# First experts: sums of the first half twelve tiles later, GpSimd's roots further up; last product rows copied SBUF to SBUF and awaited in the recurrence

## The chip, the cores and the metric

The kernel runs on one core of a Trainium2 chip. The metric is the device time of one execution in microseconds (us), as the median of several runs.

## What is computed

A decoder with two layers over x, 128 batches of 64 tokens with 128 channels. Six steps follow each other, each as `x = layernorm(x + step(x))`. Cut to what matters here:

```python
x = LN(x + self_attention(x))                # 16 heads, causal
x = LN(x + cross_attention(x, ctx))
x = LN(x + top2_experts(x))                  # the first experts
x = LN(x + memory(x))                        # an update per batch and time step, below
x = LN(x + gelu_mix(x, ctx))
x = LN(x + top1_experts(x))                  # the second experts

# top2_experts: 8 experts, each token goes to two
scores = x @ Wg.T; w, idx = top_k(scores, 2); w = softmax(w)
out = sum_e gate[e] * (silu(x @ W1[e].T) * (x @ W2[e].T)) @ W3[e].T

# memory: k = phi(rms(x) @ Wk.T), v = rms(x) @ Wv.T
def step(M, k_t, v_t):
    surprise = norm(v_t - k_t @ M)
    M = M + eta * surprise * outer(k_t, v_t)
    return (M - mean(M)) / sqrt(var(M) + 1e-5)
```

## The kernel before, in words

Each stage is a block of its own: every engine runs its own program, with semaphores between them, and at the end of a block all engines meet. A second small block, in which SyncE clears the stage's semaphores (L156 to L161), lies between two stages. A tile is 128 tokens. The order on each engine is written out by hand: a function `step(i)` is run for a rising tile number, and in it each part works on tile i plus or minus a constant.

**The first experts** (`run_experts`, with `top2` true). Before it, the tokens have been copied to HBM in the order of their experts (`tokens_by_expert`). There are 144 sorted tiles, of which the first 72 (`MID`) hold the first half of the tokens. For each tile SyncE loads `x` (four tiles at a time, L1047), TensorE turns it and multiplies (L1111, L1119, L1128), ScalarE copies and applies SiLU, VectorE makes `h` (L1247) and scales the result into `y_all` (L1264). GpSimd then stores every tile by an indirect DMA to `expert_outputs` (L1089); its program begins with 64 indirect DMAs that scatter the second half of the tokens (L838), so its stores begin late.

When all 72 tiles of the first half are stored, each token's two results can be gathered and summed. That is done while the second half's tiles run: SyncE, from tile `START - 4` on, waits for the 72 stores and then fetches groups of four token tiles (`fetch`, L1035); VectorE from tile `START` on adds them (`add`, L1192 and L1194), takes statistics (`spread`, L1208), and the variance (`moments`, L1215 and L1220) at START + 4 of each eight; GpSimd takes the inverse root (`root`, L1080); VectorE forms the shift (`shifts`, L1226) at START + 11 of each eight, waiting for the root; ScalarE normalizes (`norm`, L1144) and SyncE stores (`keep`, L1039). `START` is 72 + 24 = 96. A wait in any of these stands in the same program as the tiles' own work: SyncE's wait for the 72 stores has the loads of `x` behind it, VectorE's wait for the roots has the next tiles' `h` behind it. GpSimd takes two roots after its stores of tiles START + 5, + 13, + 21 and + 29. After tile 143 SyncE waits for the other 72 stores (`stored[1]`), and the second half's eight groups go through the same steps (the tail).

**The memory's products** (`memory_products`) make, for each tile of two batches, a row of 195 numbers per token (three Gram products of 65 columns); VectorE writes it to `row` (L1513, L1515). The recurrence wants one batch per partition, with the batch's 64 rows of 195 behind each other in the free dimension (`room`, which is the space of the later expert weights, so the profile calls it `ffn_weights`). So SyncE stores four tiles at a time to HBM (`memory_rows`, L1359) and loads them back as eight partitions of 12,480 numbers (L1364). At the block's end SyncE waits for all of these (L1375).

**The recurrence** (`memory_recurrence`) runs 64 steps of small operations on VectorE, ScalarE and GpSimd. Its first instruction on VectorE is L1646, on ScalarE L1604.

Of the kernel before, what the change touches and what calls it, by code (L numbers as in the profile page):

```python
# [16 lines left out]
P = 128  # L17
B, S, D = 128, 64, 128
NT = B * S // P
# [932 lines left out]
def run_experts(nc, f, k, xs, ys, x_out):  # L952
# [3 lines left out]
    MID = kind.ALL // 2  # L956
    START = MID + (24 if top2 else 8)
    w_up, w_down, b_up, b_down, expert_of, x_all, gate = f.w_up, f.w_down, f.b_up, f.b_down, f.expert_of, f.x_all, f.gate
# [21 lines left out]
    with ExitStack() as ctx:  # L980
# [92 lines left out]
        @block.gpsimd  # L1073
        def _(pool):

            def root(g):
                pool.wait_ge(var_ready, g + 1)
                if g >= 4:
                    pool.wait_ge(shift_ready, g - 3)
                pool.tensor_tensor(rstd[:, g % 4, :], ve[:, g % 4, :], k["half"][:, :], ALU.pow).then_inc(rstd_ready, 1)  # L1080

            pool.iota(spare[:, :], pattern=[[P, kind.ALL]], base=0, channel_multiplier=1, allow_small_or_imprecise_dtypes=True).then_inc(numbered, 1)
            pool.wait_ge(numbered, 1)
            pool.tensor_scalar(spare[:, :], spare[:, :], float(K * B * S + 1), None, ALU.add).then_inc(numbered, 1)
            for n in range(K * HALF):
                f.scatter(pool, xs, 1, n)
            for t in range(kind.ALL):
                pool.wait_ge(y_copied, t + 1)
                pool.indirect_dma_start(ys, bass.IndirectOffsetOnAxis(ap=ids[:, t:t + 1], axis=0), y_all[:, t, :], None)\  # L1089
                    .then_inc(stored[t // MID], 16)  # L1090
                u, part = (t - START) // 8, (t - START) % 8
                if t >= START and part == 5 and u < 4:
                    root(2 * u)
                    root(2 * u + 1)
            for g in range(N_G // 2, N_G):
                root(g)
# [205 lines left out]

def memory_products(nc, stage, k, x_in, w_all, w_norm, eta, rows_out, room, k_all, v_all, qt_all, eta_col):

# [8 lines left out]
    with ExitStack() as ctx:  # L1313
        mk = Maker(nc, ctx, stage)
        sb, ps, sem = mk.sb, mk.ps, mk.sem
        eta_neg = sb("eta_neg", [P, 1])
        x = sb("x", [P, 2, 4, D])
        sq = sb("sq", [P, D])
# [26 lines left out]
        batch_v = rows_out.rearrange("(g b t) r -> g b (t r)", b=8, t=S)  # L1345
        rows_back = sem("rows_back")
        passed_pe = sem("passed_pe")
# [4 lines left out]
        def _(sp):  # L1352
            def step(i):
                t = i + -1
                if t.exists() and t.c % 4 == 3:
                    n, slot, uses = four(t)
                    sp.wait_ge(row_ready, t.count())
                    sp.wait_ge(row_copied, t.count())
                    sp.dma_start(rows_v[n], row[:, slot, :, :]).then_inc(stored[slot], 16)  # L1359
                t = i + -5  # L1360
                if t.exists() and t.c % 4 == 3:
                    n, slot, uses = four(t)
# [3 lines left out]
                if t.exists() and t.c % 4 == 0:  # L1366
# [3 lines left out]
                    sp.dma_start(x[:, slot, :, :], x_v[n]).then_inc(loaded[slot], 16)  # L1370
            for c in range(-11, NT + 5):
                step(kind(0, c))
            for s in stored:
                sp.wait_ge(s, 16 * NT // 8)
            sp.wait_ge(rows_back, 16 * NT // 4)  # L1375

# [81 lines left out]
        def _(act):  # L1458
# [29 lines left out]
            act.wait_ge(eta_ready, 5)  # L1488
            skewed(act, step, 3, 0, kind)

        @block.vector
# [72 lines left out]

def memory_recurrence(nc, stage, k, room, coef, offset):

    with ExitStack() as ctx:
# [34 lines left out]
        @block.scalar  # L1602
        def _(act):
            act.activation(v_len[:, :], flat[:, VV + 1:VV + 1 + (S - 1) * (ROW + 1) + 1:ROW + 1], ACT.Sqrt).then_inc(squares, 1)  # L1604
            act.wait_ge(squares, 1)
# [24 lines left out]
        def _(dve):  # L1630
# [13 lines left out]
            lengths_v = flat[:, VV + 1:VV + 1 + (S - 1) * (ROW + 1) + 1:ROW + 1]  # L1644
            diagonal = flat[:, PP + 1:PP + 1 + (S - 1) * (ROW + 1) + 1:ROW + 1]
            m = put(ts(p_n[:, :], pp, -1.0 / N_MEM, None, ALU.mult))  # L1646
            put(ts(sv2[:, 1:S + 1], sv, 2.0, None, ALU.mult))
# [411 lines left out]
def build(nc, a, out):  # L2059
# [3 lines left out]
    with ExitStack() as ctx:  # L2063
# [11 lines left out]
        with ExitStack() as ffn_ctx:  # L2075
            f = Experts(nc, ffn_ctx, "ffn0", {"weights": a["pack_ffn0"]}, True, (part["gate0"], None), *dynamic[0])
            with ExitStack() as cross_ctx:
# [8 lines left out]
                attention(nc, "cross", k, x1, x1_biased, a["ctx_turned"], mask, attn["cross"], None, None, f, xs[0])  # L2086
            run_experts(nc, f, k, xs[0], ys[0], x1)
        rows = nc.dram_tensor("memory_rows", (B * S, ROW), F32, kind="Internal").ap()
        with ExitStack() as ffn_ctx:
            f = Experts(nc, ffn_ctx, "ffn1", {"weights": a["pack_ffn1"], "b2": a["L1_ffn_b2"]}, False, (part["gate1"], part["b_gate1"]), *dynamic[1])  # L2090
            with ExitStack() as mem_ctx:
                mm = Maker(nc, mem_ctx, "mem_state")
                coef, offset, eta = mm.sb("coef", [P, S]), mm.sb("offset", [P, 1]), mm.sb("eta", [P, 1])
                k_all, v_all, qt_all = mm.sb("k_all", [P, NT, F]), mm.sb("v_all", [P, NT, D]), mm.sb("qt_all", [P, NT, P])
                memory_products(nc, "products", k, x1, part["w_all"], part["w_norm"], part["eta"], rows, f.weights, k_all, v_all, qt_all, eta[:, :])
                memory_recurrence(nc, "recur", k, f.weights, coef, offset[:, :])
                memory_and_mixer(nc, "mixer", k, x1, flat(a["ctx_1024"]), k_all, v_all, qt_all, eta[:, :], part["w_out_t"], coef, offset[:, :], f, xs[1])
# [60 lines left out]
```

## Time and profile before

| | us |
|---|---|
| median of 3 runs | 1910.16 (1908.21 to 1913.42) |
| the profiled execution, its time | 1911.16 |
| its span, first to last instruction | 1909.4 |
| first experts, from VectorE's first sum to the last store of `x` | 907.4 to 1036.9 |
| products | 1044.0 to 1240.9 |
| recurrence | 1243.2 to 1467.0 |

The profile gives the span of one execution, with times counted from its first instruction. "Idle" stands before an instruction whose engine waited, with the engine or DMA that released it. PE is TensorE, DVE VectorE, ACT ScalarE, POOL GpSimd, SP SyncE; SPq rows are DMAs as SyncE issues them, and their length is that of issuing. The DMA share of a stretch puts a packet's whole time where the packet starts, so a value above 1 means that packets started there which ran on after it.

### The profile page before, as it was taken

How to read it: one execution, taken by the hardware profiler on the slowest of the kernel's cores; microseconds unless marked ns; L12 is line 12 of the kernel's file. 1: busy time of each engine (PE TensorE's matmuls, PEld its weight loads, DVE VectorE, ACT ScalarE, POOL GpSimd, SP SyncE). 2: the span in 40 equal slices, each digit the busy share in tenths (PEclk: the TensorE clock that was granted, in tenths of full speed). 3: DMA queues.
4: the chain of work that ended last, by engine and by line, in shares of the span. 5: the costliest groups of instructions: out<-in, count | busy, mean ns of one | idle time of the engine just before them, and what ended most of it. 6: DMA issues, size and time to landing. Idle time of an engine off the chain costs nothing. (4 is left out here: it accounts for less than half of the span.)

```text
span 1909.4 us, 59731 instructions
## 1 busy us (share of the span) xinstructions
PE 1317.5 (69%) x18142; PEld 1072.6 (56%) x18196; DVE 1314.9 (69%) x4812; ACT 1104.9 (58%) x3182; POOL 1036.1 (54%) x1500
## 2 busy tenths in 40 slices
PE   6999995988878846996690999600001787849990
PEld 4677763666656636996580677400001665639990
DVE  5999995677788764542565666488886577755575
ACT  4777773677766735774472555354444565636674
POOL 2777775333326775777772344225542453867663
PEclk9999998899999978998795999855555898979995
DMA  2444442311112222333454254400000421323344
GB/s 75 106 114 106 114 115 77 107 51 50 50 42 69 79 63 73 95 91 92 126 144 146 66 111 89 82 1 1 0 1 17 149 79 51 84 70 86 89 116 118
DMA packets 201497, 152.38 MB, mean 80 GB/s; under 512 B 20482, under 2 KB 188802, under 8 KB 200962
## 3 DMA queue, kind: packets, MB, share of 16 engines
q1 hardware_dynamic: 188034, 123.13, 24.3%
q0 software_dynamic: 13312, 27.49, 4.4%
q8 instruction: 65, 1.06, 0.2%
q14 instruction: 86, 0.70, 0.1%
HBM read 76.54 MB, written 65.54 MB: 74 GB/s over the span
## 5 line engine op out<-in xcount | busy, mean ns | idle before, releaser
L1119 PE MATMUL ffn_run_up_ps<-ffn_run_xt,ffn_run_w_now 128*128 128x128 f32 x1792 | 248.3, 283 | 49.4 <-DVE ffn_run_h L1247 19.8
L1089 POOL DMA_INDIRECT expert_outputs<-ffn_run_y_all,ffn_run_ids x224 | 219.3, 979 | 86.8 <-issue 45.5
L1119 PEld LDWEIGHTS ffn_run_up_ps<-ffn_run_xt,ffn_run_w_now 128*128 128x128 f32 x1792 | 223.8, 196 | 61.2 <-ACT ffn_run_xt L1155 33.0
L838 POOL DMA_INDIRECT tokens_by_expert<-ffn_x_all,ffn_dest x192 | 190.7, 993 | 53.4 <-issue 49.1
L392 POOL TENSOR_TENSOR cross_k_ex<-cross_kt,k_pack 128x256 f32<-128x256 f32 x128 | 76.7, 621 | 193.0 <-ACT cross_kt L591 192.9
L1128 PE MATMUL ffn_run_y_ps<-ffn_weights,ffn_run_h 128*128 x1216 | 173.6, 277 | 0.9 <-DVE ffn_run_y_all L1264 0.5
L1599 POOL TENSOR_TENSOR recur_parts<-ffn_weights,recur_cv 128x62 f32<-128x62 f32 (+30 forms) x62 | 93.4, 1507 | 146.0 <-DVE recur_cv L1676 146.0
L1843 PE MATMUL mixer_m_ps<-mixer_mine,mem_state_coef 128*64 128x64 f32 x4 | 0.5, 334 | 246.4 <-DVE mixer_off_in L1980 246.4
L1128 PEld LDWEIGHTS ffn_run_y_ps<-ffn_weights,ffn_run_h 128*128 128x128 f32 x1216 | 154.9, 193 | 1.3 <-issue 1.3
L1156 ACT COPY ffn_run_w_now<-ffn_weights 128x512 f32 x224 | 139.4, 622 | 0.0
L1843 PEld LDWEIGHTS mixer_m_ps<-mixer_mine,mem_state_coef 128*64 128x64 f32 x4 | 0.3, 204 | 246.5 <-DVE mixer_ones L1978 246.5
L1247 DVE TENSOR_TENSOR ffn_run_h<-ffn_run_up_ps,ffn_run_act 128x256 f32<-128x256 f32 x144 | 61.0, 424 | 101.5 <-ACT ffn_run_act L1163 86.4
L392 POOL TENSOR_TENSOR self_k_ex<-self_kt,k_pack 128x256 f32<-128x256 f32 x128 | 75.8, 614 | 95.9 <-ACT self_kt L591 95.8
L1822 POOL TENSOR_TENSOR mixer_rstd<-mixer_ve,k_pack 128x1 f32<-128x1 f32 x128 | 69.0, 553 | 85.4 <-DVE mixer_ve L2006 85.4
L1155 ACT COPY ffn_run_xt<-ffn_run_xt_ps 128x128 f32<-128x128 f32 x224 | 58.2, 260 | 83.4 <-PE ffn_run_xt_ps L1111 60.9
L585 ACT COPY self_prob_t<-self_pt_ps_ps 128x512 f32<-128x512 f32 x128 | 68.8, 589 | 52.0 <-PE self_pt_ps_ps L515 52.0
L1401 PE MATMUL products_idle_ps<-k_causal,k_ident_bf 128*128 128x512 bf16 x170 | 63.6, 395 | 44.1 <-DVE products_own_batch L1502 44.1
L1253 DVE TENSOR_TENSOR ffn_run_sums<-ffn_run_up_ps,ffn_weights 128x512 f32<-128x512 f32 x80 | 55.2, 690 | 48.5 <-PE ffn_run_up_ps L1119 42.5
L1111 PE MATMUL ffn_run_xt_ps<-k_pack,ffn_run_x 128*128 128x128 f32 x224 | 62.7, 282 | 36.1 <-DMA ffn_run_x<-tokens_by_expert 35.4
L1144 ACT ACTIVATE ffn_run_out<-ffn_run_r,ffn_run_shift,ffn_run_rstd 128x128 f32<-128x128 f32 x128 | 53.4, 483 | 58.6 <-DVE ffn_run_shift L1226 58.6
L683 DVE TENSOR_REDUCE cross_top<-cross_s_ps_ps 128x16 f32<-128x1024 f32 x64 | 77.6, 1213 | 11.2 <-PE cross_s_ps_ps L480 11.2
L683 DVE TENSOR_REDUCE self_top<-self_s_ps_ps 128x16 f32<-128x1024 f32 x64 | 77.6, 1213 | 10.9 <-PE self_s_ps_ps L484 10.6
(329 smaller groups left out, 4553.0 us busy)
## 6 DMA issues: line engine op xcount, KB each, us to landing
ffn_run_x<-tokens_by_expert SPq DMA_DIRECT2D x56, 260.0 KB, 3.0
tokens_by_expert<-fill_zeros SPq DMA_DIRECT2D x32, 292.5 KB, 2.8
ffn_run_yg<-expert_outputs SPq DMA_DIRECT2D x16, 512.0 KB, 4.6
memory_rows<-products_row SPq DMA_DIRECT2D x16, 390.0 KB, 4.5
ffn_weights<-memory_rows SPq DMA_DIRECT2D x16, 390.0 KB
tokens_by_expert<-fill_zeros SPq DMA_DIRECT2D x32, 162.5 KB, 2.6
ffn_weights<-in_pack_ffn SPq DMA_DIRECT2D x1, 4112.0 KB, 14.1
self_turned<-in_x_turned SPq DMA_DIRECT2D x64, 64.0 KB, 1.8
```

The source lines that it names most:

```text
L392: pool.tensor_tensor(k_ex[:, t.slot(2), b, :, :], kt[:, t.slot(2), b * S:(b + 1) * S].unsqueeze(1).to_broadcast([P, 4, S]), k["head_mask4" ...
L585: act.copy(prob_t[:, 4 * h:4 * h + 4, :], pt_ps[h][:, :, :]).then_inc(pt_copied, 1)
L683: dve.tensor_reduce(top[:, t.slot(2), :].rearrange("p (q h) -> p q h", q=4), s_ps, AX, ALU.max).then_inc(top_ready, 1)
L838: pool.indirect_dma_start(xs[h], bass.IndirectOffsetOnAxis(ap=self.dest[:, r, t:t + 1], axis=0), self.x_all[:, t, :], None)\
L1089: pool.indirect_dma_start(ys, bass.IndirectOffsetOnAxis(ap=ids[:, t:t + 1], axis=0), y_all[:, t, :], None)\
L1111: nc.tensor.transpose(xt_ps[t.slot(2)][:, 0:P], x[:, slot, t.c % 4, 0:D], k["ident"][:, :]).then_inc(x_turned, 1)
L1119: mm = nc.tensor.matmul(up_ps[t.slot(2)][:, c * P:(c + 1) * P], w_now[:, t.slot(2), c * P:(c + 1) * P], xt[:, t.slot(2), :], start=True, s ...
L1128: mm = nc.tensor.matmul(y_ps[t.slot(2)][:, 0:D], h[:, t.slot(4), c, :], w_down[:, bass.ds(e_now, 1), c, :], start=(c == 0), stop=(c == FC ...
L1156: act.copy(w_now[:, t.slot(2), :], w_up[:, bass.ds(e_ahead, 1), :].rearrange("p a n -> p (a n)")).then_inc(w_taken, 1)
L1401: nc.tensor.matmul(idle_ps[:, :], k["ident_bf"][:, :], k["causal"][:, :, :], start=True, stop=True)
L1599: pool.tensor_tensor(parts[:, (t + 1) % 2, 0:rest * n].rearrange("p (a b) -> p a b", b=n), g[:, later(t), KK + 1:KK + 1 + n], cv[:, t % 2, ...
L1822: pool.tensor_tensor(rstd[n][:, s2, :], ve[n][:, s2, :], k["half"][:, 0:1], ALU.pow).then_inc(rstd_ready[n], 1)
```

## The change

In the first experts `START` becomes 72 + 36 = 108, so all steps of the sums move twelve tiles back in the programs of SyncE, VectorE and ScalarE. GpSimd's pairs of roots no longer follow from START by eight: they come after the stores of tiles 91, 104, 117 and 130 (before: 101, 109, 117, 125). In the second experts nothing moves.

In the products the first 15 groups of four tiles still go by HBM. Each of the last four tiles is copied by two DMAs straight from `row` to its two partitions of `room`, as soon as its row is ready. The block no longer waits for what comes back: the semaphore `rows_back` lives outside, and VectorE and ScalarE wait for it at the head of the recurrence. The loads back are issued one step earlier in SyncE's program. ScalarE runs one square root on a spare column (`warm`) after its last tile.

```diff
-    START = MID + (24 if top2 else 8)
+    START = MID + (36 if top2 else 8)
+    ROOTS, APART = (START - 17, 13) if top2 else (START + 5, 8)
...
-                u, part = (t - START) // 8, (t - START) % 8
-                if t >= START and part == 5 and u < 4:
+                u, part = (t - ROOTS) // APART, (t - ROOTS) % APART
+                if t >= ROOTS and part == 0 and u < 4:
                     root(2 * u)
                     root(2 * u + 1)
...
                 t = i + -1
-                if t.exists() and t.c % 4 == 3:
+                if t.exists() and t.c >= NT - 4:
+                    n, slot, uses = four(t)
+                    sp.wait_ge(row_ready, t.count())
+                    sp.wait_ge(row_copied, t.count())
+                    for b in range(2):
+                        sp.dma_start(room[2 * t.n + b:2 * t.n + b + 1, 0:S * ROW], row[b * S:(b + 1) * S, slot, t.c % 4, :]).then_inc(rows_back, 16)
+                elif t.exists() and t.c % 4 == 3:
...
-                t = i + -5
-                if t.exists() and t.c % 4 == 3:
+                t = i + -4
+                if t.exists() and t.c % 4 == 3 and t.c < NT - 4:
...
-            for s in stored:
-                sp.wait_ge(s, 16 * NT // 8)
-            sp.wait_ge(rows_back, 16 * NT // 4)
+            for n, s in enumerate(stored):
+                sp.wait_ge(s, 16 * (NT // 8 - n))
...
             skewed(act, step, 3, 0, kind)
+            act.activation(warm[:, :], k["half"][:, 0:1], ACT.Sqrt, scale=-1.0)
...
+ROWS_BACK = 16 * (NT // 4 - 1 + 8)
...
         def _(act):
+            act.wait_ge(rows_back, ROWS_BACK)
             act.activation(v_len[:, :], flat[:, VV + 1:VV + 1 + (S - 1) * (ROW + 1) + 1:ROW + 1], ACT.Sqrt).then_inc(squares, 1)
...
+            dve.wait_ge(rows_back, ROWS_BACK)
             m = put(ts(p_n[:, :], pp, -1.0 / N_MEM, None, ALU.mult))
```

How the instructions stand now. First GpSimd's program in the first experts, before (a row is a line of the kernel, the operation with output and inputs, its size, and how many in a row):

```order
L1089 DMA expert_outputs<-ffn_run_y_all,ffn_run_ids 34817x128 x102
L1080 TENSOR_TENSOR ffn_run_rstd<-ffn_run_ve,k_pack 128x4 x2
L1089 DMA expert_outputs<-ffn_run_y_all,ffn_run_ids 34817x128 x8
...
L1089 DMA expert_outputs<-ffn_run_y_all,ffn_run_ids 34817x128 x18
L1080 TENSOR_TENSOR ffn_run_rstd<-ffn_run_ve,k_pack 128x4 x8
```

and with the change (all lines of this function are one further down):

```order
L1090 DMA expert_outputs<-ffn_run_y_all,ffn_run_ids 34817x128 x92
L1081 TENSOR_TENSOR ffn_run_rstd<-ffn_run_ve,k_pack 128x4 x2
L1090 DMA expert_outputs<-ffn_run_y_all,ffn_run_ids 34817x128 x13
L1081 TENSOR_TENSOR ffn_run_rstd<-ffn_run_ve,k_pack 128x4 x2
L1090 DMA expert_outputs<-ffn_run_y_all,ffn_run_ids 34817x128 x13
...
L1081 TENSOR_TENSOR ffn_run_rstd<-ffn_run_ve,k_pack 128x4 x8
```

The number of stores and of roots is the same, 144 and 16; only the places of the roots differ.

SyncE's program at the end of the first experts, before, from the load of tile 132 on:

```order
L1047 DMA ffn_run_x<-tokens_by_expert 128x4x130 x2
L1039 DMA x<-ffn_run_out 128x4x128 x2
L1047 DMA ffn_run_x<-tokens_by_expert 128x4x130
L1039 DMA x<-ffn_run_out 128x4x128 x2
L1035 DMA ffn_run_yg<-expert_outputs 128x4x256 x4
L1039 DMA x<-ffn_run_out 128x4x128
L1035 DMA ffn_run_yg<-expert_outputs 128x4x256
```

and with the change:

```order
L1048 DMA ffn_run_x<-tokens_by_expert 128x4x130
L1040 DMA x<-ffn_run_out 128x4x128 x4
L1036 DMA ffn_run_yg<-expert_outputs 128x4x256
L1040 DMA x<-ffn_run_out 128x4x128
L1036 DMA ffn_run_yg<-expert_outputs 128x4x256
L1040 DMA x<-ffn_run_out 128x4x128
L1036 DMA ffn_run_yg<-expert_outputs 128x4x256 x2
```

Two stores of `x` that stood before the wait for the other 72 tiles now stand between the tail's first fetches.

SyncE's program at the end of the products, before:

```order
L1359 DMA memory_rows<-products_row 128x4x195
L1364 DMA ffn_weights<-memory_rows 8x12480
L1359 DMA memory_rows<-products_row 128x4x195
L1364 DMA ffn_weights<-memory_rows 8x12480 x2
L1313 UNCONDITIONAL_BRANCH
```

and with the change:

```order
L1371 DMA ffn_weights<-memory_rows 8x12480
L1366 DMA memory_rows<-products_row 128x4x195
L1361 DMA ffn_weights<-products_row 1x64x195 x6
L1371 DMA ffn_weights<-memory_rows 8x12480
L1361 DMA ffn_weights<-products_row 1x64x195 x2
L1314 UNCONDITIONAL_BRANCH
```

The load back of group 14 (tiles 56 to 59) now stands behind the copies of tiles 60 to 62 and ahead of those of tile 63; the store and the load back of group 15 are gone.

## Rows read from the trace of the kernel before

**Rows 1.** The page's busy time of each engine
```profile
PE 1317.5 (69%) x18142; PEld 1072.6 (56%) x18196; DVE 1314.9 (69%) x4812; ACT 1104.9 (58%) x3182; POOL 1036.1 (54%) x1500
```

**Rows 2.** TensorE's waits from 811 to 1004 us: total, times, longest
```profile
PE ffn_run_up_ps L1119 <- DVE ffn_run_h L1247: 19.8, 4, 19.2
PE ffn_run_up_ps L1119 <- ACT ffn_run_w_now L1156: 16.1, 1, 16.1
```

**Rows 3.** Timeline of VectorE and SyncE around the first sums: start, length, instruction
```profile
869.09 0.34 DVE L1264 TENSOR_SCALAR ffn_run_y_all<-ffn_run_y_ps,ffn_run_gates 128x128 f32<-128x128 f32 x1
...
887.59 0.34 DVE L1264 TENSOR_SCALAR ffn_run_y_all<-ffn_run_y_ps,ffn_run_gates 128x128 f32<-128x128 f32 x1
...
903.20 0.97 SPq L1035 DMA_DIRECT2D ffn_run_yg<-expert_outputs  x2
...
907.41 0.69 DVE L1192 TENSOR_TENSOR ffn_run_r<-ffn_run_yg,ffn_x_all 128x512 f32<-128x512 f32 x1 [19.48 <-DMA ffn_run_yg<-expert_outputs]
...
914.98 0.37 DVE L1215 BATCH_NORM_AGGREGATE ffn_run_mv<-ffn_run_stats 128x2 f32<-128x6 f32 x4
...
942.35 0.16 DVE L1226 SCALAR_TENSOR_TENSOR ffn_run_shift<-ffn_run_mv,ffn_run_rstd 128x4 f32<-128x4 f32 x1 [15.03 <-POOL ffn_run_rstd L1080]
```

**Rows 4.** GpSimd's groups of instructions from 811 to 1004 us: busy, mean, idle before
```profile
L1089 POOL DMA_INDIRECT expert_outputs<-ffn_run_y_all,ffn_run_ids x144 | 140.9, 978 | 43.6 <-issue 34.1 <-DVE ffn_run_y_all L1264 9.5
L1080 POOL TENSOR_TENSOR ffn_run_rstd<-ffn_run_ve,k_pack 128x4 f32<-128x4 f32 x8 | 8.4, 1063 | 0.1
```

**Rows 5.** Timeline of GpSimd: first store, around the first roots, last store
```profile
811.27 0.96 POOL L1089 DMA_INDIRECT expert_outputs<-ffn_run_y_all,ffn_run_ids  x1 [0.30 <-issue]
...
940.26 0.96 POOL L1089 DMA_INDIRECT expert_outputs<-ffn_run_y_all,ffn_run_ids  x1 [0.30 <-issue]
941.25 2.04 POOL L1080 TENSOR_TENSOR ffn_run_rstd<-ffn_run_ve,k_pack 128x4 f32<-128x4 f32 x2
943.47 1.04 POOL L1089 DMA_INDIRECT expert_outputs<-ffn_run_y_all,ffn_run_ids  x1 [0.18 <-issue]
...
1003.04 0.95 POOL L1089 DMA_INDIRECT expert_outputs<-ffn_run_y_all,ffn_run_ids  x1 [0.30 <-issue]
```

**Rows 6.** Timeline of SyncE and VectorE where the tail begins
```profile
1005.28 2.02 SPq L1035 DMA_DIRECT2D ffn_run_yg<-expert_outputs  x4
...
1009.27 0.69 DVE L1192 TENSOR_TENSOR ffn_run_r<-ffn_run_yg,ffn_x_all 128x512 f32<-128x512 f32 x1 [7.68 <-DMA ffn_run_yg<-expert_outputs]
```

**Rows 7.** Timeline of SyncE at the end of the products
```profile
1223.63 0.36 SPq L1359 DMA_DIRECT2D memory_rows<-products_row  x1
1224.04 4.16 SPq L1364 DMA_DIRECT2D ffn_weights<-memory_rows  x2
```

**Rows 8.** Timeline of VectorE and ScalarE over the change to the recurrence
```profile
1216.34 0.22 DVE L1515 TENSOR_TENSOR products_row<-products_g_ps,products_row 128x65 f32<-128x65 f32 x1
...
1223.38 0.23 DVE L1515 TENSOR_TENSOR products_row<-products_g_ps,products_row 128x65 f32<-128x65 f32 x1
1243.23 1.28 ACT L1604 ACT_TABLE_LOAD   x1 [21.24 <-PEq L156]
1243.27 0.21 DVE L1646 TENSOR_SCALAR recur_p_n<-ffn_weights 128x64 f32<-128x64 f32 x1 [19.67 <-PEq L156]
...
1244.92 0.06 DVE L1662 MEMSET recur_r2c<- 128x1 f32 x1
...
1245.18 0.28 ACT L1610 ACTIVATE recur_state<-recur_r2c,ffn_weights 128x1 f32<-128x1 f32 x1
```

**Rows 9.** SyncE's waits from 1200 to 1245 us, the longest single one
```profile
SPq L1375 <- DMA ffn_weights<-memory_rows: 12.6, 1, 12.6
```

**Rows 10.** Windows of half a us: engines' busy time, TensorE's clock, DMA share, GB/s
```profile
1231.50:1232.00 0.50, 0.00 (x0) 0.00 (x0) 0.00 (x0) 0.00 (x0) 0.00 (x0) 0.50 1.74 200
1232.00:1232.50 0.50, 0.00 (x0) 0.00 (x0) 0.00 (x0) 0.00 (x0) 0.00 (x0) 0.50 5.23 599
```

**Rows 11.** The page's DMA issues: count, KB each, us from issue to landing
```profile
ffn_x_all<-cross_y SPq DMA_DIRECT2D x64, 64.0 KB, 1.9
```

More of the change, by code:

```diff
@@ L1300, with memory_products @@
 N_MEM = float(F * D)
-def memory_products(nc, stage, k, x_in, w_all, w_norm, eta, rows_out, room, k_all, v_all, qt_all, eta_col):
+def memory_products(nc, stage, k, x_in, w_all, w_norm, eta, rows_out, rows_back, room, k_all, v_all, qt_all, eta_col):
     with ExitStack() as ctx:
@@ L1316, in memory_products @@
         eta_neg = sb("eta_neg", [P, 1])
+        warm = sb("warm", [P, 1])
         x = sb("x", [P, 2, 4, D])
@@ L1345, in memory_products @@
         batch_v = rows_out.rearrange("(g b t) r -> g b (t r)", b=8, t=S)
-        rows_back = sem("rows_back")
         passed_pe = sem("passed_pe")
@@ L1370, in step @@
                     sp.dma_start(x[:, slot, :, :], x_v[n]).then_inc(loaded[slot], 16)
-            for c in range(-11, NT + 5):
+            for c in range(-11, NT + 1):
                 step(kind(0, c))
-            for s in stored:
-                sp.wait_ge(s, 16 * NT // 8)
-            sp.wait_ge(rows_back, 16 * NT // 4)
+            for n, s in enumerate(stored):
+                sp.wait_ge(s, 16 * (NT // 8 - n))
         @block.gpsimd
@@ L1562, in _, with memory_recurrence @@
             skewed(dve, step, 4, 1, kind)
-def memory_recurrence(nc, stage, k, room, coef, offset):
+ROWS_BACK = 16 * (NT // 4 - 1 + 8)
+def memory_recurrence(nc, stage, k, room, rows_back, coef, offset):
     with ExitStack() as ctx:
@@ L2087, in build @@
             run_experts(nc, f, k, xs[0], ys[0], x1)
+        rows_back = ctx.enter_context(nc.semaphore("rows_back"))
         rows = nc.dram_tensor("memory_rows", (B * S, ROW), F32, kind="Internal").ap()
@@ L2094, in build @@
                 k_all, v_all, qt_all = mm.sb("k_all", [P, NT, F]), mm.sb("v_all", [P, NT, D]), mm.sb("qt_all", [P, NT, P])
-                memory_products(nc, "products", k, x1, part["w_all"], part["w_norm"], part["eta"], rows, f.weights, k_all, v_all, qt_all, eta[:, :])
-                memory_recurrence(nc, "recur", k, f.weights, coef, offset[:, :])
+                memory_products(nc, "products", k, x1, part["w_all"], part["w_norm"], part["eta"], rows, rows_back, f.weights, k_all, v_all, qt_all, eta[:, :])
+                memory_recurrence(nc, "recur", k, f.weights, rows_back, coef, offset[:, :])
                 memory_and_mixer(nc, "mixer", k, x1, flat(a["ctx_1024"]), k_all, v_all, qt_all, eta[:, :], part["w_out_t"], coef, offset[:, :], f, xs[1])
```

## The prediction

> **What bounds the kernel now.** The page's busy times come first [rows 1]: no engine is busy for more than 69% of the span, so the average names no bound and each of the two places has to be read by itself.
>
> In the first experts I looked for what stops TensorE. Its waits show two long single ones, 19.2 and 16.1 us [rows 2]. The timeline says what they are [rows 3]. VectorE stood after tile 96 at 887.6 for 19.48 us until the first fetch had landed; SyncE had issued it at 903.20, when the 72nd store was through, and the loads of `x` were behind that wait. The second one is VectorE before its first shift, 15.03 us, released by GpSimd's root at 942.35. Both look like 35 us to be had. But then GpSimd has to be read over the same stretch [rows 4]: 144 stores, 140.9 us busy, and 43.6 us "idle", of which the rest of the row makes about 0.30 us before each (43.6 / 144), whether its input was long there ("issue") or not. With 8.4 us of roots that is 140.9 + 43.6 + 8.4 + 0.1 = 193.0 of the 193 us. GpSimd never truly waited: it ran from its first store at 811.27 to its last at 1003.04 [rows 5], and the stage's tail begins 2.2 us later, when SyncE fetches the second half at 1005.28 and VectorE adds at 1009.27 [rows 6]. **In the first experts the bound is GpSimd's queue**; TensorE's stalls are slack of an engine that has to wait for GpSimd anyway.
>
> Between products and recurrence no engine works. The last product row is ready at 1223.6 and the recurrence's first instruction starts at 1243.27 [rows 8]. In between lie the store of group 15 (1223.63), the loads back of groups 14 and 15 (1224.04 and, with 4.16 us for both, the second ended issuing at 1228.2) [rows 7], SyncE's wait of 12.6 us for the last of them [rows 9], so until 1240.9, and 2.4 us of block end and clearing. These 19.7 us are on the path of everything.
>
> **The change, part by part.** *Sums twelve tiles later.* Twelve tiles took 887.59 - 869.09 = 18.5 us [rows 3], so VectorE reaches its add at 906.1, and the fetch, issued at 903.2 as before because GpSimd's stores are as before, lands at 907.4: the stall of 19.5 shrinks to 1.3. SyncE comes to its wait some nine tiles after 96 (887.6 + 9 x 1.54 = 901.4), stands 2 us, and its next load is not needed yet. *Roots.* GpSimd ends store 92 (tile 91) at 811.27 + 92 x 1.27 = 928, with 1.27 a step from rows 5 ((940.26 - 811.27) / 101 = 1.277 with the slower ones in it). The first variances were ready 8 us after the landing (914.98 and a little, [rows 3]) and are so again, at 915.6: GpSimd doesn't wait. VectorE is at its first shift at 927 and waits some 3 us instead of 15. The next pairs of roots come after 13 stores and a pair, 13 x 1.27 + 2.2 = 18.7 us apart, and VectorE's eight tiles take 8 x 1.54 = 12.3 and the two groups' sums about 2 more, so it waits some 4 us for each. It then ends tile 143 near 982, where before it was 1001; TensorE gains 20 us and has nothing to do with them. *GpSimd's end:* 144 stores, 8 roots ahead of the last one, the same sums of VectorE running beside it; only what stores waited for late tiles comes back, at most what rows 4 have above 0.30 a store, 43.6 - 144 x 0.30: **0.4 us**. The two stores of `x` between the tail's fetches take SyncE about 0.4 us each (0.36 for the one in rows 7). They stand behind the first fetch, and VectorE works on each group before it needs the next: nothing; without that cover 0.8 us. Second experts, `warm` and SyncE's earlier load back: the table load of 1.28 us [rows 8] moves into ScalarE's idle end of the products. VectorE's preparation covers most of it: it asked for the first root at 1244.98, ScalarE gave it from 1245.18, so **0.2 us**. The 15 other loads back are issued next to a load of `x` that they don't hold up: nothing.
>
> *Last rows.* Removed are the store and load back of group 15, and the clearing (2.4 us) now runs while the data is under way: it would let the recurrence begin at about 1227. What decides is when `rows_back` is full, that is the later of load back 14 and of tile 63's two copies, and all stand in one queue. A load back is measured: the packets of the one for group 15 start from 1231.5 to 1232.5 and add up to (1.74 + 5.23) x 0.5 x 16 = 55.8 us of a DMA engine [rows 10], for eight partitions **7.0 us** each, and 1232 + 7.0 is 1.9 us short of the landing at 1240.9. Since it was issued by 1228.2 and started only at 1231.5, it had queued behind load back 14, whose own 7 us had begun at about 1225.2: the queue is served in order.
>
> Now the copies. Tile 60's row is ready at 1216.6 and the others follow every 2.35 us [rows 8]. Issue to first packet took 1.1 us (1224.04 to about 1225.2), so tile 60 starts at 1217.7. One tile is 99,840 bytes into two partitions; call its time T. No row shows a copy of this shape. Slow end: if a partition takes what each of the eight took, 49,920 bytes in 7.0 us, then T = 7.0. Quick end: if the eight partitions together set the pace (399,360 bytes in 7.0 us), T = 1.75, or less, since 64 KB from SBUF to SBUF land in 1.9 us altogether [rows 11]. Between ends a factor of four apart I take the middle by ratio, **T = 3.5**: two partitions side by side do more than a quarter of what eight do, and less than all. As 3.5 is above the tiles' 2.35, they queue: tiles 60 to 62 end at 1217.7 + 10.5 = 1228.2, load back 14 (behind them, and ahead of tile 63) at 1235.2, the half of tile 63 that shares its DMA engines at 1237.0, landing 1.9 later: 1238.9. In short, start = 1226.6 + 3.5 T. Against 1243.27 that is **4.4 us**.
>
> The Trainium skill, page "SBUF — State Buffer", section "Door 1: The DMA port swizzle", says that DMA bandwidth goes by how many of 16 ports the partitions reach, four neighbours sharing one of 27.2 GB/s. By it a tile's two partitions share one port, T would be 3.67 and the start 1239.4. The load back, which reaches two such ports, moved 57 GB/s, which agrees with 2 x 27.2; no row shows fewer than eight partitions.
>
> Sum: 4.4 + 0.4 + 0.2 = 5.0 us. The profiled execution took 1911.16, which makes 1906.2; the median of the runs is 1.0 lower, so I forecast **1905.2**.
>
> **Rivals.**
> 1. *The copies are quick* (T well under 2.35). Then nothing queues, load back 14 is issued at 1222.4, starts at 1223.5, ends at 1230.5, tile 63 with it, landed at 1232.7: 10.6 + 0.6 = 11.2 us, **1899.0**. For it: DMAs of 64 KB land in 1.9 us. Against it: those reach 128 partitions, and these two.
> 2. *Slower: a partition takes only 7.1 GB/s*, so T = 7.0. The place is SyncE's DMA queue from 1217 on, where each tile blocks the next and the load back behind them. Start at 1226.6 + 24.5 = 1251.1, 7.8 later than now, less 0.6: 7.2 us slower, **1917.4**. It decides from T = 4.8 on. For it: it is exactly the rate seen per partition. Against it: eight at a time may have been held by something they share.
> 3. *The copies just pay for themselves*: T between 4.3 and 5.3, start within 2 us of 1243.3, **1909 to 1911**.
> 4. *The stalls of TensorE pay*: 19.2 + 16.1 less some 10 that stay, 25 us and 5 more, **1880**. Only if GpSimd's stores sped up as well; rows 4 speak against it.
>
> **How the numbers follow.** Forecast 0.50, quick 0.24, slower 0.14, level 0.10, stalls 0.02. For this kernel 0.3% is 5.7 us, about what a measurement can tell. The forecast's own range, T from 2.7 to 4.3, is a gain of 8 to 2, so it lies on both sides of that bound and gives 0.20 to faster and 0.30 to the same. Faster: 0.20 + 0.24 + 0.02 = 0.46; same: 0.30 + 0.10 = 0.40; slower 0.14. The range reaches down to the quick case, 1898.5, and up to 1914, leaving out most of the slower case (0.10) and some 0.05 below.
>
> **What would show it.** Right: GpSimd's last store of the stage at 1002 to 1003 with no gap before it, while VectorE's last `y_all` is near 982; no wait of TensorE over 5 us there; the recurrence's first instruction on VectorE near 1239, counted with what the experts gave, and waiting for a DMA. Wrong: GpSimd waiting for a variance; packets of the copies that are over before the next tile's are issued (rival 1); or a start after 1243 (rivals 2 and 3).

## The result, and the profile after

The changed kernel ran in **1904.72 us** (median of 18 runs, 1900.61 to 1910.1), the kernel before on the same chip in 1910.84 (18 runs). The medians are 6.1 us apart; the ratio is 0.9971, 95% interval 0.996 to 0.9983, which is 5.5 us with 3 to 8 inside the interval. The profiled execution has a span of 1903.8 us, 5.6 below that of before.

**First experts.** GpSimd's groups from 811 to 1004 us of the changed kernel, to be read beside [rows 4]:

```profile
L1090 POOL DMA_INDIRECT expert_outputs<-ffn_run_y_all,ffn_run_ids x144 | 139.4, 968 | 43.4 <-issue 37.3 <-DVE ffn_run_y_all L1265 6.1
L1081 POOL TENSOR_TENSOR ffn_run_rstd<-ffn_run_ve,k_pack 128x4 f32<-128x4 f32 x8 | 8.1, 1027 | 0.1
```

and its timeline at the first store, the first roots and the last store (start, length, instruction), beside [rows 5]:

```profile
810.81 0.95 POOL L1090 DMA_INDIRECT expert_outputs<-ffn_run_y_all,ffn_run_ids  x1 [0.30 <-DVE ffn_run_y_all L1265]
...
927.34 2.04 POOL L1081 TENSOR_TENSOR ffn_run_rstd<-ffn_run_ve,k_pack 128x4 f32<-128x4 f32 x2
929.57 1.04 POOL L1090 DMA_INDIRECT expert_outputs<-ffn_run_y_all,ffn_run_ids  x1 [0.18 <-issue]
...
1000.51 0.96 POOL L1090 DMA_INDIRECT expert_outputs<-ffn_run_y_all,ffn_run_ids  x1 [0.30 <-issue]
```

The sum is the same to 2 us: 139.4 + 43.4 + 8.1 + 0.1 = 191.0 for 193.0. The roots moved from 941 to 927 and nothing else on this engine did. TensorE's and VectorE's waits over the same stretch (total, times, longest), beside [rows 2, 3]:

```profile
PE ffn_run_up_ps L1120 <- ACT ffn_run_w_now L1157: 10.8, 4, 4.3
PE ffn_run_up_ps L1120 <- DVE ffn_run_h L1248: 2.5, 2, 2.3
```

```profile
DVE ffn_run_shift L1227 <- POOL ffn_run_rstd L1081: 19.1, 8, 7.0
DVE ffn_run_r L1193 <- DMA ffn_run_yg<-expert_outputs: 3.9, 3, 2.7
```

Both long stalls of TensorE are gone: waits of these two kinds add up to 13.3 us, where they were 35.9, and VectorE's last `y_all` came at 976.8 where before it came at 1001.2. Yet from GpSimd's first store to its last it took 189.7 us, and before 191.8. An engine gained 24 us, and the stage at most 2. Even these 2 need not be the change's: with the sums where they were, another execution took 190.5 (the rows alone, below).

**Products to recurrence.** SyncE's timeline at the end of the products, beside [rows 7]:

```profile
1205.60 0.29 SPq L1371 DMA_DIRECT2D ffn_weights<-memory_rows  x1
1205.99 0.36 SPq L1366 DMA_DIRECT2D memory_rows<-products_row  x1
1215.77 0.29 SPq L1371 DMA_DIRECT2D ffn_weights<-memory_rows  x1
1216.15 0.36 SPq L1366 DMA_DIRECT2D memory_rows<-products_row  x1
1217.20 6.08 SPq L1361 DMA_DIRECT2D ffn_weights<-products_row  x6
1226.95 0.29 SPq L1371 DMA_DIRECT2D ffn_weights<-memory_rows  x1
1227.35 1.38 SPq L1361 DMA_DIRECT2D ffn_weights<-products_row  x2
```

ScalarE and VectorE over the same change of stage, beside [rows 8]:

```profile
1222.62 1.28 ACT L1496 ACT_TABLE_LOAD   x1
...
1237.93 0.21 DVE L1658 TENSOR_SCALAR recur_p_n<-ffn_weights 128x64 f32<-128x64 f32 x1 [13.72 <-DMA ffn_weights<-products_row]
...
1239.76 0.29 ACT L1621 ACTIVATE recur_state<-recur_r2c,ffn_weights 128x1 f32<-128x1 f32 x1 [1.08 <-DVE recur_r2c L1674]
```

The last product row started at 1223.98, the recurrence at 1237.93: a gap of 13.95 us where it was 19.89, so 5.9 gained. Releaser and place are the forecast ones, a DMA that VectorE waits for; the table load moved into the products.

Windows of 2 us from the changed kernel (busy time of five engines, TensorE's clock, DMA share, GB/s) show when the last transfers started:

```profile
1225.00:1227.00 2.00, 0.00 (x0) 0.00 (x0) 0.00 (x0) 0.00 (x0) 0.00 (x0) 0.88 0.60 61
1227.00:1229.00 2.00, 0.00 (x0) 0.00 (x0) 0.00 (x0) 0.00 (x0) 0.00 (x0) 0.50 1.93 220
1229.00:1231.00 2.00, 0.00 (x0) 0.00 (x0) 0.00 (x0) 0.00 (x0) 0.00 (x0) 0.50 0.06 15
...
1233.00:1235.00 2.00, 0.00 (x0) 0.00 (x0) 0.00 (x0) 0.00 (x0) 0.00 (x0) 0.50 0.10 8
1235.00:1237.00 2.00, 0.00 (x0) 0.00 (x0) 0.00 (x0) 0.00 (x0) 0.00 (x0) 0.50 0.18 17
```

Load back 14's packets all start from 1227 to 1229; those of tile 63's copies that share its DMA engines start from 1234 on, behind it, and land at 1237.9.

One thing was new. SyncE issued load back 14 only at 1226.95, with tile 63's copies behind it; rival 1 had it at 1222.4. The page's row of the stores to HBM says why, their time to landing being 4.5 us before:

```profile
memory_rows<-products_row SPq DMA_DIRECT2D x15, 390.0 KB, 10.1
```

The change swapped each load back with the store issued beside it ([rows 7] and above). A store now stands in the queue behind a load back to eight partitions and lands after 10.1 us (the median), and the next load back waits for that landing. The store of group 14, issued at 1216.15, took 10.8 us, to 1226.95, where SyncE issues load back 14.

What held it, and the copies with it, the trace shows too. Load back 13, issued at 1215.77, is eight packets of 49,920 bytes, one for each of eight of the 16 DMA engines. They start from 1216.65 and end between 1221.4 and 1223.8. Windows of the changed kernel over that time, in the columns of the windows above:

```profile
1216.00:1217.00 1.00, 1.00 (x14) 0.76 (x13) 0.58 (x3) 0.23 (x2) 0.58 (x2) 1.00 2.75 349
1217.00:1223.00 6.00, 5.77 (x55) 3.84 (x53) 3.40 (x12) 3.48 (x14) 1.16 (x4) 1.00 0.27 62
1223.00:1227.00 4.00, 0.61 (x11) 0.39 (x8) 0.52 (x2) 1.11 (x2) 0.00 (x0) 0.94 0.61 93
```

From 1217 to 1223 packets of 6 x 62 = 372 KB started. One of 50 KB is load back 13's, so 322 KB are of what was issued behind it: the store of 399 KB and the copies of tiles 60 to 62, 300 KB in all, 699 KB together. It is about half, what the eight free DMA engines could take. The rest moved from 1223 on, 372 KB in 4 us (16 KB of them not of these DMAs). So half of each of these copies, issued from 1217.2 on, stood behind load back 13 until about 1223, and then behind the other half of the store.

### The profile page after: what moved, and what is told of

It reads as the page before. It is cut to its first block and busy times, and to the rows that moved or that the text cites. A ratio compares the mean times of both kernels' runs of the same rounds, so it can differ in the third digit from the quotient of the medians.

```text
span 1903.8 us, 59793 instructions
## 1 busy us (share of the span) xinstructions
PE 1327.2 (70%) x18195; PEld 1072.9 (56%) x18196; DVE 1314.4 (69%) x4812; ACT 1105.8 (58%) x3183; POOL 1033.9 (54%) x1500
## 3 DMA queue, kind: packets, MB, share of 16 engines
q8 instruction: 65, 1.06, 0.2%
## 5 line engine op out<-in xcount | busy, mean ns | idle before, releaser
L1157 ACT COPY ffn_run_w_now<-ffn_weights 128x512 f32 x224 | 139.4, 623 | 0.1
L1407 PE MATMUL products_idle_ps<-k_causal,k_ident_bf 128*128 128x512 bf16 x201 | 75.1, 397 | 65.7 <-DVE mem_state_eta L1506 65.7
L683 DVE TENSOR_REDUCE cross_top<-cross_s_ps_ps 128x16 f32<-128x1024 f32 x64 | 77.7, 1213 | 11.7 <-PE cross_s_ps_ps L480 11.5
## 6 DMA issues: line engine op xcount, KB each, us to landing
memory_rows<-products_row SPq DMA_DIRECT2D x15, 390.0 KB, 10.1
ffn_weights<-in_pack_ffn SPq DMA_DIRECT2D x1, 4112.0 KB, 14.6
```

Of the source, the lines that this page charges most:

```text
L683: dve.tensor_reduce(top[:, t.slot(2), :].rearrange("p (q h) -> p q h", q=4), s_ps, AX, ALU.max).then_inc(top_ready, 1)
L1157: act.copy(w_now[:, t.slot(2), :], w_up[:, bass.ds(e_ahead, 1), :].rearrange("p a n -> p (a n)")).then_inc(w_taken, 1)
L1407: nc.tensor.matmul(idle_ps[:, :], k["ident_bf"][:, :], k["causal"][:, :, :], start=True, stop=True)
```

## The experiments

Each kernel ran beside the kernel before, and "gap" is the time from the start of the last product row's last instruction to the recurrence's first on VectorE. A stage that no edit touched still differs between executions: GpSimd's first store of the stage fell anywhere from 807.7 to 815.4 us in the profiles here. So causes are read from stretches inside a trace, and the times only from medians.

**The two halves apart.** First the experts' edit alone (`START`, `ROOTS`, `APART` as in the change; products as before):

> Only the edit in the first experts (START and the places of the roots). If GpSimd's queue is the bound there: its last store of the stage still starts at 1000 to 1003 us, VectorE's last y_all near 977, and the time falls by 0.5 to 2.5 us against the kernel before. If TensorE's stalls were on the path: 20 us or more less. The clock of TensorE at the head of the products is watched: the changed kernel showed it fall back to 1.2 GHz there, and lost 3 us.

Then the rest of the change without them:

> Only the edit in the products and the recurrence. Theory of the queue in order: the gap from the last product row to the recurrence's first instruction is about 13.7 us as in the changed kernel, 19.7 before, so 6 us less in time. If the gain of the change was made in the experts instead, the time stays within 2 us of before.

Measured: sums only 1910.97 us, ratio 0.9993 (0.9983 to 1.0003); rows only 1906.74, ratio 0.9976 (0.9964 to 0.9987). From GpSimd's first store to its last, 190.2 us with the sums late and 190.5 without; last `y_all` at 980.3 and 1000.1. The gap is 19.95 and 14.33. The rows carry the gain. Twelve tiles of delay gave VectorE 20 us and the stage a quarter of a microsecond, which is my 0.4 and too small to tell from none. Executions with the same code in this stage differ by more: 191.8 us before and 190.5 with the rows alone.

**Is GpSimd's queue the bound?** If it is, what leaves that queue must come back in full, wherever the sums stand. The roots of the first experts are left out (VectorE writes the variance plus epsilon in their place, so these tokens are not normalized), once with the sums late and once with them early:

```diff
             def root(g):
+                if top2:
+                    return
...
+                if top2:
+                    dve.tensor_scalar(rstd[:, s4, :], mv[:, s4, :, 1], LN_EPS, None, ALU.add).then_inc(rstd_ready, 1)
+                    return
```

> The changed kernel without the 16 inverse roots of the first experts: GpSimd takes none, VectorE writes variance + eps in their place (the numbers after it are others, the work is the same). If GpSimd's queue is the bound of the stage, its last store starts 4 x 1.95 = 7.8 us earlier, near 993 to 995, and the tail's eight groups lose their trip to GpSimd as well, up to 2 us each where it is on the chain: 8 to 15 us less than the changed kernel. If TensorE or VectorE bound it, the first part does not show.

> The same omission in the kernel before (sums from tile 96, rows by HBM). TensorE's stall of 19 us for the 72 stores stays, that of 16 us for the root goes. If GpSimd's queue is the bound: last store again near 994 to 995, the same as in e5, and the time falls against the kernel before by as much as e5 falls against the changed kernel. If the stalls counted, this one falls by 8 us more or less than e5.

Measured: 1897.12 us late, ratio 0.9933 (0.9917 to 0.995), and 1900.14 early, ratio 0.995 (0.9933 to 0.9968). Against the changed kernel the first is 7.6 us less by the medians, a little under the 8 to 15 expected: the roots came back, but the tail gave only 0.9 more (from GpSimd's last store to the products' first instruction 40.2 us where it was 41.0). GpSimd from first to last store: 182.1 and 182.5 us. Its row in the first of the two:

```profile
L1092 POOL DMA_INDIRECT expert_outputs<-ffn_run_y_all,ffn_run_ids x144 | 139.5, 969 | 43.9 <-issue 35.1 <-DVE ffn_run_y_all L1274 8.8
```

143 steps of 0.969 busy and 0.305 between are 182.2 us; the 8 us of the eight roots went from the stage whole (189.7 to 182.1). In the early version VectorE still stood for the fetch, 19.9 us at the longest, and it cost nothing again. **The stage ends when GpSimd has issued 144 indirect DMAs and its roots**, shown from both sides.

**The queue's order at the end of the products.** Two ways to let tile 63's copies off from behind load back 14. In the first, load back 14 is issued after the loop over tiles:

```diff
-                if t.exists() and t.c % 4 == 3 and t.c < NT - 4:
+                if t.exists() and t.c % 4 == 3 and t.c < NT - 8:
...
+            n, slot, uses = four(kind(0, NT - 5))
+            sp.wait_ge(stored[slot], uses * 16)
+            sp.dma_start(room[bass.ds(n * 8, 8), 0:S * ROW], batch_v[n]).then_inc(rows_back, 16)
```

> The changed kernel with the load back of group 14 moved behind the copies of tile 63. Theory: SyncE stood for the landing of store 14 (at 1226.95) with tile 63's copies behind it, issued 3.1 us late; now these go at once and the load back ends last: issued at 1227, 7.0 us and 1.9 to land, start near 1236.3, 1 to 2 us earlier than in the changed kernel. If the copies themselves are what is slow (T of 3.5 or more), the start stays at 1238 or later.

In the second the loads back stand where they stood before the change, so that each store is first again:

```diff
-                t = i + -4
+                t = i + -5
```

> The changed kernel with the load back of a group again behind the next group's store, as before the change, so load back 14 stands behind the copies of tile 63. Theory: the store no longer lands behind a load back (4.5 us in place of 10.1), nobody waits for it, load back 14 is issued 1.4 us after the last row and lands 10 us later: gap from last row to recurrence 11.5 to 12 us against 13.95, so 2 us less than the changed kernel. If the copies are the slow part, the gap stays at 14.

Measured: 1905.58 us, ratio 0.9977 (0.9962 to 0.9992), gap 16.21; and 1905.88, ratio 0.997 (0.9956 to 0.9983), gap 14.60. SyncE in the second:

```profile
1214.69 0.36 SPq L1366 DMA_DIRECT2D memory_rows<-products_row  x1
1215.10 0.41 SPq L1371 DMA_DIRECT2D ffn_weights<-memory_rows  x1
1217.24 8.14 SPq L1361 DMA_DIRECT2D ffn_weights<-products_row  x8
1225.43 0.49 SPq L1371 DMA_DIRECT2D ffn_weights<-memory_rows  x1
```

and its stores on the page:

```profile
memory_rows<-products_row SPq DMA_DIRECT2D x15, 390.0 KB, 4.8
```

Store first, the landing is back at 4.8 us from 10.1: what stands ahead in the queue made the difference. But the gap didn't shrink to the 11.5 to 12 us expected; nor did the first order give its 1 to 2 us. Three executions with the products of the change had gaps of 13.95, 14.33 and 15.25 us (the changed kernel, the rows alone, the late sums without roots), so 14.60 can't be told from the change, and 16.21 is above all three. The copies of four tiles and load back 14 have to go through the queue in any order, and the next runs look at the copies.

**T, the time of one tile's copies.** All 64 tiles go from SBUF to SBUF, none by HBM (`rows_back` becomes two semaphores, one for each half of the row buffers), so that the pace shows T where it is above the products' own pace (2.64 us a tile, the same in the kernel before, the changed one and both halves):

```diff
-                if t.exists() and t.c >= NT - 4:
+                if t.exists():
...
-                        dve.wait_ge(stored[slot], (uses - 1) * 16)
+                        dve.wait_ge(rows_back[slot], (uses - 1) * 128)
```

> All 64 tiles are copied SBUF to SBUF, no row goes by HBM. It measures T, one tile's two copies. If T is under the tiles' 2.65 us, the products keep their pace and the gap to the recurrence falls from 13.7 to 3 or 4 us, 10 us less than the changed kernel. If T is 3.5, as the prediction took it, VectorE waits for its row buffers and the products grow by about 64 x 0.85 = 54 us; at T = 7.0 by 280 us.

Measured: 1937.69 us, ratio 1.0135 (1.0116 to 1.0154), a pace of **3.15 us** a tile on the average; the fours went in 11.3 to 17.3 us once the buffers were full. VectorE's waits from 1060 to 1270 us:

```profile
DVE products_row L1508 <- DMA ffn_weights<-products_row: 28.6, 12, 6.7
```

That is the pace of the whole loop with 99,840 bytes a tile into two neighbouring partitions, 31.7 GB/s. The loads of `x` stand in the same queue, and two tiles go into one group of four partitions and the next two into the next, so it is not what one copy takes alone. Then the same bytes, same count of DMAs, but a tile's two batches 64 partitions apart (batches stand permuted, so the later stages use the wrong batch's coefficients; the amount of work is the same):

```diff
-  sp.dma_start(room[2 * t.n + b:2 * t.n + b + 1, 0:S * ROW], row[...]).then_inc(rows_back[slot], 16)
+  sp.dma_start(room[t.n + 64 * b:t.n + 64 * b + 1, 0:S * ROW], row[...]).then_inc(rows_back[slot], 16)
```

> As e4 (all tiles copied), but a tile's two batches go to partitions t and 64 + t in place of 2t and 2t + 1 (so the recurrence's batches are permuted and the result with them). If what limits the copies is the place written, neighbouring partitions sharing one way in, each tile now uses two of them and T is halved: the products' pace returns from 3.15 to 2.64 us a tile and the time to that of the changed kernel or below (1895 to 1903). If the descriptors or the reading side limit them, nothing changes against e4 (1937).

Measured: 1896.24 us, ratio 0.9926 (0.991 to 0.9943), pace 2.64, gap 5.84. Source, bytes and count of DMAs are the same, so the place written decides. How near is too near, and is it the permutation that made the later stages quick? Three more. The first keeps 64 apart and makes the mixer's selection matrix follow (`pattern=[[-64, 2], [-1, NT]]` for `[[-1, 2], [-2, NT]]`), so each batch gets its own coefficients again:

> The copies of all 64 tiles go to partitions t and 64 + t as in the earlier run, and the mixer's selection matrix (mine) now reads the coefficients by the same rule, so the whole reference is computed. Nothing else differs. Theory (the place written sets T): pace 2.64 us a tile, gap from the last product row to the recurrence's first instruction 5 to 6.5 us, time 1896 to 1897.5, ratio 0.993 to before. Rival (the permuted run won elsewhere, in work that its wrong batches made cheaper): more than 1900.

The second puts them four apart, also with the matrix to match (the lines below leave out that its tile is viewed as groups of four):

```diff
+  sp.dma_start(room[n * 8 + t.c % 4 + 4 * b:n * 8 + t.c % 4 + 4 * b + 1, 0:S * ROW], row[...]).then_inc(rows_back[slot], 16)
...
-  pattern=[[-1, 2], [-2, NT]], channel_multiplier=1)
+  pattern=[[-4, 2], [-8, NT // 4], [-1, 4]], channel_multiplier=1)
```

> All 64 tiles copied; a tile's two batches go to partitions four apart (8n + j and 8n + j + 4), with the selection matrix to match. Theory A (what is shared is a way into four neighbouring partitions, as the load back's 57 GB/s over eight partitions suggested): two ways are used, T is near 1.6, pace stays 2.64, gap 5 to 7 us, time near 1896. Theory B (distance counts, for instance 32 or 64 partitions): pace near 3.15 us a tile and some 1935 us, as with neighbours.

The third puts them two apart, with batches permuted again:

> All 64 tiles copied; a tile's two batches go to partitions two apart, in the same four (4m and 4m + 2, or 4m + 1 and 4m + 3). The batches stand permuted, so the later stages compute with the wrong batch's coefficients; the amount of work is the same. Theory A (groups of four share one way in): T 3.1, pace near 3.15, near 1935 us. Theory B (only direct neighbours, an even and the next odd partition, collide): pace 2.64 and near 1896.

| apart | us | ratio to before (95%) | us a tile | gap |
|---|---|---|---|---|
| 1 | 1937.69 | 1.0135 (1.0116 to 1.0154) | 3.15 | 11.79 |
| 2 | 1936.68 | 1.0155 (1.0126 to 1.0184) | 3.13 | 12.29 |
| 4 | 1892.85 | 0.9909 (0.9887 to 0.9932) | 2.64 | 6.17 |
| 64, permuted | 1896.24 | 0.9926 (0.991 to 0.9943) | 2.64 | 5.84 |
| 64, mapped | 1897.57 | 0.9932 (0.9915 to 0.9949) | 2.64 | 5.56 |

The page's rows of the copies, to landing, two apart and four apart:

```profile
ffn_weights<-products_row SPq DMA_DIRECT2D x128, 48.8 KB, 9.7
```

```profile
ffn_weights<-products_row SPq DMA_DIRECT2D x128, 48.8 KB, 5.5
```

Windows of 100 us in the middle of the products, two apart (first) and four apart, the last two columns DMA share and GB/s:

```profile
1100.00:1200.00 100.00, 90.89 (x753) 62.24 (x752) 56.76 (x286) 45.73 (x189) 34.70 (x93) 0.95 0.90 53
```

```profile
1100.00:1200.00 100.00, 100.00 (x902) 70.58 (x903) 68.61 (x338) 53.66 (x225) 42.02 (x113) 1.00 0.59 62
```

Two apart, TensorE is busy for 90.9 of 100 us and the DMA engines for 90% of the time, at 53 GB/s; four apart TensorE is never idle and the DMA engines move more in less. The step between 2 and 4 is the whole effect; 64 apart brings nothing more than 4. With no HBM trip and no narrow load back left, the gap falls to 6 us. The four-apart kernel, with its batches in their places, is **18.6 us faster than the kernel before** (four runs, 13 to 22 us inside the interval), and its median lies 11.9 below that of the change: it beats both. The two with 64 apart have medians 3 to 5 us higher, but their gaps are shorter than its 6.17, so nothing in the traces explains that difference and I don't claim it.

The Trainium skill, page "SBUF — State Buffer", section "Door 1: The DMA port swizzle", says that four neighbouring partitions share one port of 27.2 GB/s. The rows agree on the four. On the size they decide nothing. By an estimate from the page's figure a tile alone would take 3.67 us, and the mean pace was 3.15, but that mean runs over copies into two groups by turns. Within one round of four tiles, two apart, the packets of single microseconds started at 48 GB/s, then fell:

```profile
1132.00:1133.00 1.00, 1.00 (x11) 0.53 (x10) 0.72 (x6) 0.51 (x3) 0.39 (x1) 1.00 1.21 48
...
1134.00:1135.00 1.00, 1.00 (x9) 0.91 (x9) 0.84 (x7) 0.51 (x3) 0.05 (x1) 1.00 1.26 27
1135.00:1136.00 1.00, 1.00 (x13) 0.55 (x12) 0.56 (x4) 0.88 (x4) 0.54 (x1) 1.00 1.09 23
```

Which group a packet goes to is not in the trace, so what one group takes is not shown.

## Why the prediction was right, and where not

The forecast was 1905.2 us, and the median is 1904.7. Step by step:

- **GpSimd's queue bounds the experts; 0.4 us from the sums.** Right, shown by both runs without roots, and by the two halves apart (190.2 against 190.5 us). The prediction named the 35 us of TensorE's stalls and dropped them for a sum over another engine; that was the step that mattered most. Within it: the last `y_all` was to come near 982 (975.1 to 982.1 in the profiles with the sums late and the roots kept), and no wait of TensorE over 5 us (longest 4.3). VectorE's waits for a pair of roots were to be 3 us and then 4 each: they were 2.1, 4.6, 4.6 and 7.8, in all 19.1. The two stores of `x` between the tail's fetches took 0.51 and 0.67 us and delayed nothing: the add came 6.5 us after GpSimd's last store (6.2 before).
- **T = 3.5, start = 1226.6 + 3.5 T, gain 4.4.** The result came near, the path to it did not hold. The prediction let tile 60's copies start at 1217.7 and filled the queue with three tiles' copies, 3 T = 10.5 us, to 1228.2. It knew that a load back takes eight of the DMA engines for 7 us, and used it for tile 63 behind load back 14, but not for tiles 60 to 62 behind load back 13. On the shared half the trace has load back 13 to about 1223, then half of the store, and only then the copies, all through by about 1228. So load back 14's packets started at 1227.85, 0.3 us from the forecast, for another reason: that is luck. From the start of the last row's last instruction the forecast has 4.8 us to load back 14's packets, 7.0 for them, 1.8 for the half of tile 63 and 1.9 to land, 15.5 in all. The trace has 3.9, 8.0, 0.7 and 1.4, which is the 13.95, and so 5.9 gained instead of 4.4. Putting the measured mean pace of 3.15 into the formula gives a gap of 14.3, near the 13.95 and 14.33 measured, but this doesn't confirm it: the term is not what filled the time, and T alone, in a queue with nothing else, was not measured.
- **"The 15 other loads back ... nothing".** A missed step: I listed that the loads back move one step forward next to a load of `x`, and didn't see that each was now ahead of a store in the same queue. The store landed about 5.6 us later, and load back 14 was issued at 1226.95. Its packets started 0.9 to 1.4 us after that, and load back 13's took 0.9, so it met a nearly empty queue: the copies of tiles 60 to 62 got through in the same half microsecond. Which of the two would have held it longer alone isn't shown. With the store first it was issued at 1225.43, and its packets started from 1228.35 to 1231.03, behind the copies of all four tiles: there the copies held it.
- **Table load, 0.2 us.** From the recurrence's start to its first root it took 1.91 us before and 1.83 now. Right in kind, 0.1 in size.
- **The sum.** 5.0 forecast. The medians moved by 5.5 to 6.1, which is what the gap gave.
- **Rivals.** Quick copies (1899.0) need T under 2.35, and all copies done at once. With two neighbours the mean pace was 3.15, and load back 13 ahead of them would have held half of each until 1223 even so. The kernels with different groups ran in 1892.85 to 1897.57, but they have no load back at all and so don't test this rival. The slower rival rested on 7.1 GB/s per partition: eight partitions at a time got that much each, while two at a time got more than twice it, 31.7 / 2 = 15.9 GB/s in the mean. That the eight share what their two groups of four take fits with it. The rival in which TensorE's stalls pay fell with the first experiment.

What misled in the single profile of the changed kernel: from its first instruction to the third row the products took 21.3 us instead of 18.3, as TensorE's clock fell back once on the way up. Its windows of 2 us, the clock in the column before the last two (0.50 is 1.2 GHz, 1.00 is 2.4):

```profile
1050.00:1052.00 2.00, 0.29 (x2) 0.25 (x2) 0.29 (x1) 1.38 (x3) 0.36 (x2) 1.00 0.00 0
1052.00:1054.00 2.00, 2.00 (x10) 1.43 (x9) 1.10 (x6) 1.08 (x5) 0.76 (x3) 0.61 0.07 12
1054.00:1056.00 2.00, 2.00 (x15) 1.04 (x14) 0.57 (x2) 0.36 (x3) 0.58 (x2) 0.50 0.44 131
...
1060.00:1062.00 2.00, 2.00 (x20) 1.44 (x18) 1.51 (x8) 1.06 (x5) 0.42 (x1) 1.00 0.00 0
```

TensorE was busy for 0.29 of the 2 us ahead of the fall. The two halves apart took 18.4 us for this stretch and the later kernels 18.3 to 20.0 (those near 20 without a fall: their clock rose later), so 3 us of this one execution are not the change's.

**Still open:** whether the roots can leave GpSimd's queue in a kernel that keeps them (8 us in the stage, by the two runs without them). And what the copies would take with nothing ahead of them, which no run here has. The two orders with load back 14 last, with gaps of 16.2 and 14.6 us, differ in what stood ahead of the copies. In the first the store was again behind load back 13, whose packets ended up to 1.8 us after the last row's start (1222.71 against 1220.90). Load back 14 was issued 5.2 us after the last row (1226.06), and its last packet started 9.0 us after it. In the other order load back 13 ended 0.4 us before the last row's start (1223.57 against 1224.02), load back 14 was issued 1.4 us after it (1225.43), and its last packet started 7.0 us after it. These 2.0 us are more than the 1.6 between the gaps; one execution of each was read.

## What to carry to other kernels

A long stall of the busiest engine is worth nothing where another engine's queue is full from end to end: add up that queue over the stage (busy, issue gaps and all) before counting the stall as a gain. Two copies at a time into one group of four neighbouring partitions were slower here than into two groups; put what is written at the same time into different groups, even if an index elsewhere has to follow. When a DMA moves by one place, read what now stands ahead of it in its queue, on which of the DMA engines, and who waits for its landing. A forecast that comes out is not yet a sum that holds: look for each of its terms in the trace.

## What the runs showed of the hardware

- From SBUF to SBUF, a tile's two copies (99,840 bytes) one or two partitions apart went at 3.13 to 3.15 us a tile in the mean, with the loads of `x` in the same queue; four or 64 apart they kept up with TensorE's 2.64 us, 37.8 GB/s or more.
- A load back to eight partitions was eight packets of 49,920 bytes on eight of the 16 DMA engines, 4.8 to 7.1 us each (load back 13 of the changed kernel). Half of what was issued behind it waited; half went on.
- A store of 399 KB to HBM landed in 4.5 to 4.8 us, and in 10.1 (median) behind a load back to eight partitions in the same queue.
- An indirect DMA of 128 rows cost GpSimd 0.97 to 0.98 us and 0.30 until the next, 144 times in a row, in every kernel here.
- One root of 128 x 4 on GpSimd took 1.03 to 1.06 us; leaving out eight of them shortened the stage by 7.6 us with the sums late and by 8.0 to 9.3 with the sums early.
- Issuing a copy of one partition took SyncE 0.46 to 0.74 us, a store of 128 partitions 0.36 us.
